# Attention stage: three elementwise operations go from GpSimd's queue to VectorE's

## What was changed

The three functions move from GpSimd's program to VectorE's, with the same operations, shapes and semaphores. In VectorE's order of a pass, `products3` and `sums2` stand between the bias additions and the statistics, and `biased`, which now works on the group that is one ahead instead of two, stands between the statistics and the reciprocals. GpSimd's passes hold the scatters alone. ScalarE, TensorE and the DMA queues are programmed as before.

```diff
--- before.py
+++ after.py
@@ -1041,6 +1041,30 @@
             v.wait_ge(s["ld_attn"], 80)
             v.wait_ge(s["const_ones"], 4)
             nc.vector.memset(cum[:], 0.0).then_inc(s["cum3"], 1)
+            def sums2(i):
+
+                v.wait_ge(s["ld_back0"], (i + 1) * 16)
+                for b in range(GB):
+                    at = ds(i * GT + b * TB, TB)
+                    nc.vector.tensor_tensor(xsum[:, b], res[:, at, :], back0_sb[:, at, :], ALU.add) \
+                        .then_inc(s["res2"], 1)
+
+            def products3(i):
+
+                for b in range(GB):
+                    v.wait_ge(s["qkv_b"], (i * GB + b + 1) * TB)
+                    nc.vector.tensor_tensor(kv_rows[:, b], qkv[:, b, :, D:2 * D], qkv[:, b, :, 2 * D:3 * D],
+                                            ALU.mult).then_inc(s["key_value"], 1)
+
+            def biased(i):
+
+                for b in range(GB):
+                    n = i * GB + b
+                    v.wait_ge(s["ln2"], n + 1)
+                    wait(v, s["res3"], n - b)
+                    nc.vector.tensor_tensor(x2b[:, b], x2[:, b], battn.unsqueeze(1).to_broadcast([P, TB, D]),
+                                            ALU.add).then_inc(s["x_b"], 1)
+
             def stats2(i):
                 for b in range(GB):
                     norm_stats(v, "2", b, i * GB + b)
@@ -1143,7 +1167,7 @@
             def shifts3(i):
                 shifts("3", i)
 
-            pipeline3((0, shifts3), (1, bias3), (2, stats2), (1, inverses), (0, route3), (2, shifts2),
+            pipeline3((0, shifts3), (1, bias3), (1, products3), (2, sums2), (2, stats2), (1, biased), (1, inverses), (0, route3), (2, shifts2),
                       (1, weights3), (0, place3), (1, sums3))
 
 
@@ -1564,31 +1588,6 @@
             blocks(g, TURNS2, 4, turn2)
 
 
-            g.wait_ge(s["ld_attn"], 80)
-            def sums2(i):
-
-                g.wait_ge(s["ld_back0"], (i + 1) * 16)
-                for b in range(GB):
-                    at = ds(i * GT + b * TB, TB)
-                    nc.gpsimd.tensor_tensor(xsum[:, b], res[:, at, :], back0_sb[:, at, :], ALU.add) \
-                        .then_inc(s["res2"], 1)
-
-            def products3(i):
-
-                for b in range(GB):
-                    g.wait_ge(s["qkv_b"], (i * GB + b + 1) * TB)
-                    nc.gpsimd.tensor_tensor(kv_rows[:, b], qkv[:, b, :, D:2 * D], qkv[:, b, :, 2 * D:3 * D],
-                                            ALU.mult).then_inc(s["key_value"], 1)
-
-            def biased(i):
-
-                for b in range(GB):
-                    n = i * GB + b
-                    g.wait_ge(s["ln2"], n + 1)
-                    wait(g, s["res3"], n - b)
-                    nc.gpsimd.tensor_tensor(x2b[:, b], x2[:, b], battn.unsqueeze(1).to_broadcast([P, TB, D]),
-                                            ALU.add).then_inc(s["x_b"], 1)
-
             def scatter3(k, i):
 
                 done = s[("scat3a", "scat3b")[i % 2]]
@@ -1625,7 +1624,7 @@
                 .then_inc(s["const_ones"], 1)
             g.wait_ge(s["const_ones"], 4)
             g.wait_ge(s["st_fill"], 32)
-            pipeline3((2, sums2), (-1, firsts3), (1, products3), (-1, seconds3), (2, biased))
+            pipeline3((-1, firsts3), (-1, seconds3))
 
             g.wait_ge(s["st_zero"], 16)
```

## The computation

```python
x = _layernorm(x + ffn0(x))                       # its residual sum and norm: tag "2"
def _L1_attn_ref(x, Wqkv, bqkv, Wout, bout):
    qkv = jnp.einsum('btd,de->bte', x, Wqkv) + bqkv
    q, k, v = jnp.split(qkv, 3, axis=-1)
    q = q / jnp.linalg.norm(q, axis=-1, keepdims=True)
    k = k / jnp.linalg.norm(k, axis=-1, keepdims=True)
    kv = jnp.sum(k * v, axis=-2, keepdims=True)
    out = q * kv
    return jnp.einsum('btd,de->bte', out, Wout) + bout
x = _layernorm(x + _L1_attn_ref(x, ...))          # tag "3"
# the last layer routes each token of this x to two of 8 experts
logits = xf @ w_g
topv, topi = jax.lax.top_k(logits, 2)
```

## Baseline

| | |
|---|---|
| time, median of 3 runs | 709.55 us (708.76 to 710.51) |
| the profiled execution's own time | 704.73 us |
| its span, first to last instruction | 702.9 us |
| mean granted TensorE clock | 0.867 |
| busy: PE, DVE, ACT, POOL | 517.0, 330.0, 278.8, 344.5 us |
| the chain that ended last, L1607 (the scatters) | second 3%, first 1% of the span |

### Its profile

One profiled execution on the slowest core, in us unless ns is written; L12 is line 12 of the kernel. 1 busy time (PEld: TensorE's weight loads), 2 busy tenths in 40 slices (PEclk: granted clock), 3 DMA queues, 4 the chain that ended last, 5 costly groups with the idle time before them and its releaser, 6 DMA issues.

```text
span 702.9 us, 10995 instructions
## 1 busy us (share of the span) xinstructions
PE 517.0 (74%) x2974; PEld 421.1 (60%) x2975; DVE 330.0 (47%) x1040; ACT 278.8 (40%) x683; POOL 344.5 (49%) x366
## 2 busy tenths in 40 slices
PE   4989998989968339888817677651079999999900
PEld 2735746648547238888815556441069999999800
DVE  2237286595575515545417576552023333333336
ACT  3333344343001114445426657841024444444407
POOL 2227254574643523443443247877714555555555
PEclk9999999999989659999969777955579999999955
DMA  8699900000132121211130001111134443344175
GB/s 319 227 307 341 358 1 1 23 8 30 32 119 72 48 69 47 62 51 46 44 99 22 0 13 44 39 51 51 54 100 134 124 133 124 119 120 134 40 212 157
DMA packets 62398, 69.83 MB, mean 99 GB/s; under 512 B 7520, under 2 KB 55402, under 8 KB 61458
## 3 DMA queue, kind: packets, MB, share of 16 engines
q1 hardware_dynamic: 55442, 56.57, 26.1%
q0 software_dynamic: 6912, 12.75, 5.5%
HBM read 38.85 MB, written 32.00 MB: 101 GB/s over the span
## 4 chain that ended last, share of the span: by engine, by line
PE 53%; issue 14%; DVE 11%; POOL 11%; ACT 5%; DMA 4%; SPq 1%; POOLq 0%; DVEq 0%; ACTq 0%
PE bank L782 10%; PE bank L791 10%; PE bank L650 6%; PE bank L516 5%; PE bank L658 5%; PE bank L497 4%; POOL second L1607 3%; PE bank L600 2%; PE bank L707 2%; POOL x_slots L1502 2%; DVE acc L826 2%; DVE prod L838 2%; ACT eo L1351 1%; POOL first L1607 1%; PE bank L773 1%
## 5 line engine op out<-in xcount | busy, mean ns | idle before, releaser
L1556 POOL DMA_INDIRECT back<-kspec,back x119 | 116.0, 975 | 147.9 <-DVE kspec L1030 57.3
L791 PE MATMUL bank<-spec,folded 128*128 128x128 f32 x640 | 83.9, 275 | 0.0
L791 PEld LDWEIGHTS bank<-spec,folded 128*128 128x128 f32 x640 | 80.6, 192 | 2.0
L782 PE MATMUL bank<-km_b,spec 128*128 128x256 f32 x320 | 78.0, 388 | 1.1 <-ACT km_b L1416 1.1
L1176 DVE TENSOR_SCALAR kspec<-bank,gated 128x128 f32<-128x128 f32 x80 | 28.1, 351 | 102.4 <-PE bank L791 102.4
L1422 ACT ACTIVATE folded<-bank 128x512 f32<-128x512 f32 x80 | 47.8, 597 | 62.6 <-PE bank L782 62.6
L516 PE MATMUL bank<-dft,spec 128*128 128x256 f32 x256 | 60.9, 390 | 10.6 <-POOL spec L1473 10.3
L782 PEld LDWEIGHTS bank<-km_b,spec 128*128 128x128 f32 x320 | 58.8, 194 | 8.5 <-issue 0.9
L497 PE MATMUL bank<-eo,dft 128*128 128x512 f32 x128 | 59.4, 610 | 2.8 <-DVE conv L850 2.1
L516 PEld LDWEIGHTS bank<-dft,spec 128*128 128x128 f32 x256 | 48.4, 195 | 20.4 <-POOL spec L1473 11.9
L838 DVE TENSOR_TENSOR prod<-bank,kspec 128x512 f32<-128x512 f32 x64 | 39.7, 682 | 31.3 <-PE bank L497 29.5
(11 more groups left out here) (196 smaller groups left out, 970.4 us busy)
## 6 DMA issues: line engine op xcount, KB each, us to landing
second<-blank SPq DMA_DIRECT2D x1, 5280.0 KB, 22.8
first<-blank SPq DMA_DIRECT2D x1, 5280.0 KB, 38.1
gated<-first SPq DMA_DIRECT2D x40, 132.0 KB, 2.1
xs<-second SPq DMA_DIRECT2D x40, 132.0 KB, 2.2
back<-blank SPq DMA_DIRECT2D x1, 4096.0 KB, 33.6
zs<-back SPq DMA_DIRECT2D x6, 512.0 KB, 7.3
gated<-x_slots SPq DMA_DIRECT2D x40, 66.0 KB, 1.8
km_b<-in_kernel_dft SPq DMA_DIRECT2D x3, 768.0 KB, 9.4
```

Of the source, the lines that this page charges most:

```text
L782: ins = nc.tensor.matmul(bank[4 * a + c // 2][:, (c % 2) * 2 * P:(c % 2 + 1) * 2 * P], fc[:, u, c * P:(c + 1) * P], pairT[:, a, :], start= ...
L791: ins = nc.tensor.matmul(bank[2 + k][:, 0:D], hid1[:, a, c, k * P:(k + 1) * P], proj[:, u, c, :], start=(c == 0), stop=(c == HC - 1))
L1556: nc.gpsimd.indirect_dma_start(out=dst, out_offset=bass.IndirectOffsetOnAxis(ap=back[:, q, u:u + 1], axis=0), in_=y[:, buffer, u, :], in_o ...
```

## Expected

The prediction took GpSimd's scatter queue to set the attention stage's end. Its terms, 5.4 (queue) - 3.8 (VectorE's slip) + 0.6 (comparison) = 2.2 us faster, gave 707.3 us, between 703.8 and 711.2 us.

## On the chip

The kernel now needs 1.4% less time.

| | before | after |
|---|---|---|
| median of 5 runs | 709.55 us | 697.16 us |
| ratio, with its 95% interval | | 0.9856 (0.9815 to 0.9897) |
| the profiled execution's own time, span | 704.73, 702.9 us | 701.03, 699.3 us |
| mean granted TensorE clock | 0.867 | 0.868 |
| busy: PE, DVE, ACT, POOL | 517.0, 330.0, 278.8, 344.5 us | 521.5, 338.7, 278.9, 316.4 us |

By the medians the kernel became 12.4 us faster; the forecast was 2.2 us. The recorded ratio is not the quotient of the two medians, which is 0.9825: it stands for about 10 us, 7 to 13 us by its interval. GpSimd gave up 28.1 us of work and VectorE took on 8.7 us net.

What follows compares the result with a forecast made beforehand.

Steps and rivals of the forecast that it cites:

- Where the change acts: End of the attention stage: set by GpSimd's queue, whose last row scatter ends at 508.6 us before the expert stage loads.
- The queue's part: GpSimd's third group of scatters: starts when its positions are ready, not behind elementwise pairs, a gain of 5.4 us.
- what the start itself needs: Third group's first scatter on GpSimd: starts some 0.4 us behind its positions, ready at 461.43 us in before.
- The fourth group's positions: VectorE's positions for GpSimd's fourth group of scatters: should come just in time, at about 485 us.
- VectorE's slip: First pass: six moved operations ahead of VectorE's reciprocals delay everything behind them by 3.8 us.
- ahead of ScalarE's norms: Next passes: six more operations fill 3.8 us of the 7.05 us before ScalarE's norms, so the slip should not grow.
- The step that failed: Passes behind the first: the slip should not grow, and only a slow comparison may give back time, 0.6 us.
- one slow comparison: VectorE comparison beside a GpSimd operation: 0.93 us instead of 0.23 us, which may give back 0.6 us.
- The rival named in the prediction: VectorE slower beside scatters, or TensorE's clock falling: two passes slip about 2.5 us each, about 712.4 us; slower 0.16.

## Afterwards

### Why the prediction was wrong

The prediction was that the kernel would take 707.3 us, 2.2 us less than before, between 703.8 and 711.2 us. It took 697.16 us. Times below that are counted from the stage's start are counted from the first residual sum of the attention stage; a pass is one turn of VectorE through its stages, and the positions are the places that VectorE works out for the rows that GpSimd scatters.

**Where the change acts: right.** The end of the attention stage is the last of 64 row scatters in GpSimd's queue, and the last layer waits for it. With nothing changed but a wait that starts the third group's scatters 5.0 us later, the kernel after took 0.9921 of before instead of 0.9820 to 0.9856. That is 5 to 7 us, so the delay passes through.

**The queue's part, 5.4 us (the third group's scatters no longer stand behind elementwise operations): right in kind and nearly in size.** In before the third group's scatters started 5.9 us behind their positions, in after 1.1 us. The difference is 4.8 us in each of two traces of before. The prediction took 0.4 us for what the start itself needs, which no row supports; in after it is 0.9 us from the end of the positions' cast. The fourth group's positions were forecast just in time for the queue, at about 485 us. They came at 482.0 us of the span, 120.8 us from the stage's start, where the forecast had 125.9 us, and 0.7 us before GpSimd was through with the third group's scatters.

**VectorE's slip, 3.8 us in the first pass: right at the place where it was worked out.** The first reciprocals came 3.4 us later (20.9 instead of 17.5 us from the stage's start). The moved operations took 0.64 us each, pipelined (1.29 us a pair), against 1.27 us on GpSimd, and in the later passes they fitted ahead of ScalarE's norms, as predicted. What the prediction had not counted is that TensorE, idle for 5.73 us before those reciprocals' matmuls, then ran them at the lower clock: sixteen took 3.55 us instead of 1.92 us (granted clock 0.50 instead of 1.00, idle before them 2.12 us), and the first pass became 5.4 us longer than in the first trace of before. In a second trace of before, that pass ran at the lower clock too and was only 2.2 us shorter than in after.

**The step that failed: that nothing else in the passes changes, but for 0.6 us given back by one slow comparison.** That was the term of the sum that was mis-sized: it measured 7.4 us. The three passes behind the first became 2.9, 3.1 and 1.5 us shorter, 7.4 us in all, the same within 0.1 us in two traces of each kernel. The cause of most of it is that GpSimd's elementwise operations block those operations of VectorE that read two inputs from SBUF. In before, five shift operations, small ones on 128x4 elements in the layer norm behind the attention, took 0.8 to 1.2 us instead of 0.16 us, each ending within 0.1 us of the GpSimd addition beside it, and a comparison took 0.93 instead of 0.23 us. That is 5.2 us straight on the chain of the passes. VectorE's bias additions stand behind the shift operations, so TensorE's next ten matmuls came late and twice ran in part at the lower clock, 5.16 and 4.91 us instead of 3.46 us (granted 0.67 and 0.70 instead of 1.00). That the lateness brought the clock down is an inference: the same ten ran at full clock behind an idle time of 2.29 us in one run and of 2.00 us in after. The two terms make 8.4 us, of which some was presumably hidden behind other engines. The products of keys and values also came late in before, as they stood behind eight scatters: TensorE waited 2.31 and 3.44 us for them in the third and fourth pass. But VectorE had no idle time before the copies that take up TensorE's sums of these products (from 433.34 and 458.60 us), so this wait did not delay the positions there. So the third group's positions came 2.1 us earlier (5.2 us against the second trace of before), where the prediction had them 3.2 us later.

The experiment that shows the blocking: with eight idle additions put back on GpSimd in the kernel after, four at the end of the first pass and four at the end of the second, three of four shift operations were blocked again, the two passes became 1.0 and 2.6 us longer, the matmuls took 5.16 us again in one of them, and the third group's positions came 3.6 us later. With GpSimd busy for about the same time at the same places by memsets, which read nothing, the shift operations took 0.16 us, the matmuls 3.46 us, and the two passes were 0.9 and 0.5 us shorter than in after and not longer. The Trainium skill, page "SBUF — State Buffer", section "Who interferes with whom", states this rule: a VectorE instruction with two SBUF inputs contends with a GpSimd instruction that reads SBUF, not with one that only writes it; and it calls what they share an exclusive lock. The traces agree: 1.10 us beside an addition, until that addition ends, and 0.16 us beside a memset.

The rows for it stood in the profile before the prediction was made: shift operations of 1.12, 1.10, 1.17, 1.10 and 0.81 us next to others of the same form at 0.16 us. Only the slow comparison was read and priced.

**Sum.** In the prediction's own terms it is 4.8 - 5.4 + 7.4 = 6.8 us, where the prediction had 5.4 - 3.8 + 0.6 = 2.2 us. The main cause of the measured outcome is thus twofold: the third group's scatters start 4.8 us less behind their positions because GpSimd's queue is clear, and the positions themselves come 2.1 to 5.2 us earlier because VectorE is no longer blocked, though it has more to do. (The 5.2 us are against the trace of before whose first pass was 3.2 us longer at a lower clock; that part has nothing to do with blocking.) Together 6.9 to 10.0 us at the third group's first scatter, and 6.7 to 9.8 us at the last scatter's end. No run separates the two parts in before. GpSimd's queue there ran almost without a break from 411.47 us, when VectorE's sums released it, to the third group's start at 467.26 us, so unblocked operations on VectorE would probably have moved the queue forward as well. In time, only the queue's part was isolated; the blocking's part was read from the traces (3.6 us of positions), since in the run that had it the queue was late as well.

**What stays open.** The medians differ by 11.2 to 12.4 us. The traces give 6.7 us in the stage in the first comparison and 9.8 us in the second, and the traced executions as a whole differ by only 3.7 and 7.6 us. So the stage explains 6.7 to 9.8 us, and the rest of the medians' difference is not explained by any trace. The profiled executions of after took 701.03 and 700.84 us, 3 to 5 us more than its other runs mostly did, and had a mean clock of 0.868 where the others had 0.872 to 0.879. They enter the stage 1.5 to 2.2 us later than those of before. So the rest may be TensorE's clock in layers that the change does not touch, but no trace shows such a run.

**The rival named in the prediction** (VectorE slower beside the scatters, or a falling clock in stretched passes, 712.4 us) did not come true as a whole. Beside the scatters the moved additions took 1.28 to 1.31 us a pair, as without them. The clock did fall in the first pass, from 0.75 to 0.69, and rose in the three behind it, from 0.76, 0.75 and 0.81 to 0.80, 0.79 and 0.85.

### What to carry to other kernels

- In a timeline, compare each small operation's duration with the shortest of the same form. Here one of 0.16 us took 1.1 us because it waited inside itself for another engine, and no idle time showed it. If it has two SBUF inputs, look at what GpSimd reads just then.
- An elementwise operation moved from GpSimd to VectorE costs its own time there but can give back what it had blocked. Here that was 5.2 us for all of them, more than the 3.4 us by which they delayed the first pass.
- Work put early into a queue that issues transfers can use up the slack of everything behind it: 5 us of memsets in front of the first group's scatters, tied to a wait for the sums, started these 10 us later and the third group's still 4.4 us later.

### What was not expected of the hardware

- An addition of 128x512 on GpSimd held up an operation of VectorE on 128x4 elements for its whole remaining length, up to 1.0 us above 0.16 us. An operation with one SBUF input (reciprocal, 0.14 to 0.18 us) or with one of two inputs in PSUM (bias addition, 3 in 1.47 us) ran beside it unhindered.
- A late engine can cost TensorE twice, once as idle time and once as clock: ten matmuls took 5.16 or 4.91 us instead of 3.46 us behind idle times of 2.17 and 3.39 us. It was not so each time. Behind 2.00 us in after, and 2.29 us in the run with eight additions, they took 3.46 us.
- A few scatters took 1.50 us instead of 0.98 us in the kernels whose VectorE had the additions, 2 of 64 in after. Both stood beside a pair of VectorE's moved operations (those from 424.93 and 449.65 us), but other scatters beside such pairs took 0.98 us, so the cause is open. The longest in before took 1.02 us.
